# Moving a group's finish and projection into the next group's attention, with the next maxima running ahead

### What does this kernel compute?

```python
x = x + tanh(g_xattn[0]) * xattn0(layernorm(x), ctx)
x = x + tanh(g_ffn[0]) * quantised_ffn(layernorm(x))
# 16 heads of 8, 512 queries, 154 context rows, 4 batches
q, k, v = x @ w_q + b_q, ctx @ w_k + b_k, ctx @ w_v + b_v
x = x + tanh(g_xattn[1]) * ((softmax(q k^T * scale) v) @ w_o + b_o)
# 4 experts, each token goes to its best two, 4 batches
for e in experts:
    xg = tokens of this batch that chose e            # 1 to 4 tiles of 128
    q, k, v = xg @ wq[e] + bq[e], ...
    y = (softmax(0.5 * q k^T, masked) v) @ wo[e] + bo[e]
    out[tokens] += w_tok * y
x = x + tanh(g_ffn[1]) * out
```

### Which lines change?

`finish` and `project_out` of a group are called from inside the next group's `attend` on TensorE, at steps 2 and 4 (0 and 1 for one-tile groups), and use bank 5; after the last group of a stage they are called by themselves. The scores for the next maxima are issued at 4/3 of the former rate, so they end after three quarters of the steps, and where the next group has the same size `turn_maxima` is called two steps later, still inside the attention, into bank 2. ScalarE's attention is written out without its loop, and takes its two copies (`keep_tokens`, `keep_maxima`) in between the exponentials. VectorE adds the last output after the first quarter of the heads' maxima.

```diff
+        def last_output(tq):
+            return (0, 1) if tq == 1 else (2, 4)
+
+        def turn_step(tq, tk):
+            n = 4 * tk * shape_of(tq)[1]
+            x = (3 * n + 3) // 4 + 2
+            return x if x < n - 1 else None
...
# TensorE
-            def attend(g, tq, tk, after=None):
+            def attend(g, tq, tk, after=None, finish_last=None, project_last=None):
...
+                same = after is not None and after[1] == tq
+                f_at, p_at = last_output(tq)
+                t_at = turn_step(tq, tk) if same else None
...
-                    if x == SB - 1:
-                        pe.wait_ge(x_added, groups + 1)
+                    if x == SB - 2:
+                        pe.wait_ge(t_free, pe.snap(n_t) + 2)
...
                     if m == 0:
-                        pe.wait_ge(v4_full, groups + 1)
+                        pe.wait_ge(v4_full, begun + 1)
+                    if cp == 1 and kt == 0:
+                        wait_count(pe, x_added, n_g, 1)
...
                 for x in range(len(steps)):
                     scores(x)
-                    while y * len(steps) < (x + 1) * len(m_steps):
+                    if finish_last and x == f_at:
+                        finish_last()
+                    if project_last and x == p_at:
+                        project_last()
+                    while (same or x >= p_at) and y < len(m_steps) and 3 * y * len(steps) < 4 * (x + 1) * len(m_steps):
                         c, qt, i = m_steps[y]
                         max_bank(before_m, y, m_at, c, qt, i, after[3], after[2])
                         y += 1
                     m, i = steps[x]
                     if m and i == min(2, banks - 1):
                         av(m - 1)
+                    if x == t_at:
+                        turn_maxima()
...
             def turn_out(tq):
                 pe.wait_ge(o_free, pe.snap(n_c) + 2)
-                wait_count(pe, u_kept, n_g, 1)
-                wait_count(pe, x_added, n_g, 1)
...
-                attend(b, TB, 2, None if last else (b + 1, TB, 256, 2))
+                attend(b, TB, 2, None if last else (b + 1, TB, 256, 2), finish_last, project_last)
                 turn_out(TB)
                 if not last:
-                    pe.wait_ge(m_free, pe.snap(n_m) + 2)
-                    turn_maxima()
                     with pe.If(b < B - 3):
                         context_prepare()
-                finish(b, TB, False)
-                project_out(b, False)
...
             def expert_prepare(which):
+                wait_count(pe, nms_full, n_nm)
...
                 turn_out(v)
-                pe.wait_ge(m_free, pe.snap(n_m) + 2)
-                turn_maxima()
+                if last or turn_step(v, v) is None:
+                    turn_maxima()
                 with pe.If(this < NG - 3):
                     expert_prepare(group_at((this + 3) % NG))
-                finish(this, v, True)
-                project_out(pe.snap(group_at(this) % E), True)
+                pe.reg_mov(t_last, v)
+                pe.reg_mov(e_last, pe.snap(group_at(this) % E))
...
# ScalarE
                 wait_count(act, t_full, a_t, 1)
-                if loops == 1:
-                    one_pass(0)
-                else:
-                    with act.Fori(0, loops, 1) as it:
-                        one_pass(it * blocks)
+                x = 0
+                for m in range(4 * tk):
+                    for i in range(banks):
+                        act.wait_ge(s_full, act.snap(a_s) + (x + 1))
+                        if i == 0:
+                            act.wait_ge(av_done, act.snap(a_mac) + (m + 1))
+                        nc.scalar.activation(PB[m % 2][:, i * hp * N:(i + 1) * hp * N], s_bank[x % SB][:, 0:hp * N], ACT.Exp)\
+                            .then_inc(s_free, 1)
+                        if x == last_output(tq)[0]:
+                            keep_last()
+                        if m and m % tk == 0 and i == min(2, banks - 1):
+                            keep_output(m // tk - 1)
+                        if x == turn_step(tq, tk):
+                            keep_next()
+                        x += 1
+                keep_output(3)
...
# VectorE
-            def maxima(w, n, mh):
+            def maxima(w, n, mh, then=None):
...
-                    with dve.Fori(0, 4, 1) as c:
+                    def heads(c):
                         with dve.Fori(0, w, 1) as q:
...
+                    heads(0)
+                    if then:
+                        then()
+                    with dve.Fori(1, 4, 1) as c:
+                        heads(c)
...
-                add_out(batch, gates[:, 3:4])
+                dve.nop()
+            add_last()
```

More of the change, by code:

```diff
@@ L339, in shape_of @@
             hp = {1: 4, 2: 2, 3: 1, 4: 1}[tq]
-            blocks = 4 if tq == 1 else 2
-            return hp, 4 // hp, P * tq, blocks, 4 // blocks
+            return hp, 4 // hp, P * tq
+        def last_output(tq):
[4 more added lines that the diff above has]
+            return x if x < n - 1 else None
         def max_shape(tq):
@@ L761, in _ @@
             n_c = counter(pe, "n_c")
+            n_a = counter(pe, "n_a")
             n_t = counter(pe, "n_t")
@@ L789, in maxima @@
                     pe.reg_add(n_m, n_m, len(steps))
-            def attend(g, tq, tk, after=None):
-                hp, banks, N = shape_of(tq)[:3]
+            def attend(g, tq, tk, after=None, finish_last=None, project_last=None):
+                hp, banks, N = shape_of(tq)
                 at = pe.snap((g * S) % HS, min_val=0, max_val=HS - S)
@@ L801, in attend @@
                 before_m = pe.snap(n_m)
-                groups = pe.snap(n_g)
+                begun = pe.snap(n_a)
+                same = after is not None and after[1] == tq
+                f_at, p_at = last_output(tq)
+                t_at = turn_step(tq, tk) if same else None
                 def scores(x):
@@ L840, in attend @@
                         av(m - 1)
+                    if x == t_at:
+                        turn_maxima()
                 av(4 * tk - 1)
+                pe.reg_add(n_a, n_a, 1)
                 pe.reg_add(n_s, n_s, len(steps))
@@ L861, in turn_maxima @@
                 for q in range(TB):
-                    t = nc.tensor.transpose(bank[0][:, :].bitcast(BF16)[0:3 * H, q * P:(q + 1) * P],
+                    t = nc.tensor.transpose(bank[2][:, :].bitcast(BF16)[0:3 * H, q * P:(q + 1) * P],
                                             nm[:, q, :, :].rearrange("p r h -> p (r h)"), identb[:, 0, :])
@@ L889, in _, with context_prepare @@
             pe.wait_ge(c_k_kept, 4)
-            def context_prepare():
+            def context_prepare(turned=True):
+                if turned:
+                    wait_count(pe, nms_full, n_nm)
                 pe.reg_add(n_x, n_x, 1)
@@ L898, in context_prepare, with finish @@
                 nc.tensor.matmul(bank[1][:, :], Wqk[:, 0, :], xT, start=True, stop=True).then_inc(q_full, 1)
-            def finish(g, tq, expert):
+            def finish(tq, expert):
                 if expert:
@@ L906, in finish @@
                     for q in range(tq):
-                        t = nc.tensor.matmul(bank[6][:, :], ON[:, q, :], GT[:, q, :], start=(q == 0), stop=(q == tq - 1))
+                        t = nc.tensor.matmul(bank[5][:, :], ON[:, q, :], GT[:, q, :], start=(q == 0), stop=(q == tq - 1))
                 else:
@@ L910, in finish @@
                     for q in range(tq):
-                        t = nc.tensor.transpose(bank[6][:, q * P:(q + 1) * P], ON[:, q, :], ident[:, :])
+                        t = nc.tensor.transpose(bank[5][:, q * P:(q + 1) * P], ON[:, q, :], ident[:, :])
                 t.then_inc(u_full, 1)
@@ L918, in project_out @@
                     w = Wo[:, bass.ds(e, 1), :].rearrange("p e d -> p (e d)") if expert else cWo[:, :]
-                    t = nc.tensor.matmul(bank[7][:, i * D:(i + 1) * D], Usb[:, i * P:(i + 1) * P], w, start=True, stop=expert)
+                    t = nc.tensor.matmul(bank[5][:, i * D:(i + 1) * D], Usb[:, i * P:(i + 1) * P], w, start=True, stop=expert)
                     if not expert:
-                        t = nc.tensor.matmul(bank[7][:, i * D:(i + 1) * D], ones[0:1, :], cBo[:, :], start=False, stop=True)
+                        t = nc.tensor.matmul(bank[5][:, i * D:(i + 1) * D], ones[0:1, :], cBo[:, :], start=False, stop=True)
                 t.then_inc(y_full, 1)
-            context_prepare()
+            context_prepare(False)
             wait_count(pe, q_kept, n_x)
-            context_prepare()
+            context_prepare(False)
             ready(1)
@@ L940, in context, with finish_last, project_last @@
                 pe.reg_add(n_b, n_b, 1)
-                attend(b, TB, 2, None if last else (b + 1, TB, 256, 2))
+                def finish_last():
+                    if last:
+                        finish(TB, False)
+                    else:
```

(116 more changed lines are left out.)

### What does the profiler show before the change?

One profiled execution on the slowest core, in us unless ns is written; L12 is line 12 of the kernel. 1 busy time (PEld: TensorE's weight loads), 2 busy tenths in 40 slices (PEclk: granted clock), 3 DMA queues, 4 the chain that ended last, 5 costly groups with the idle time before them and its releaser, 6 DMA issues.

```text
span 1289.1 us, 21685 instructions
## 1 busy us (share of the span) xinstructions
PE 884.1 (69%) x4681; PEld 391.8 (30%) x4729; DVE 685.6 (53%) x1423; ACT 505.6 (39%) x920; POOL 186.4 (14%) x223
## 2 busy tenths in 40 slices
PE   4675207168778755577768887868777878878876
PEld 2452105022332233334434443232323223222212
DVE  6227884166546145534345565646575764756501
ACT  1213831006446522033315453225342554646373
POOL 6000002000100010014223333121302204020010
PEclk9656757558899866669859999589898999999898
DMA  2000000333210100111322224304130402200001
GB/s 71 1 0 1 0 0 7 37 29 34 25 12 0 26 1 9 27 29 25 41 32 32 30 30 43 38 12 46 21 35 7 50 1 34 21 2 0 2 1 35
DMA packets 49492, 27.19 MB, mean 21 GB/s; under 512 B 16757, under 2 KB 49310, under 8 KB 49438
## 3 DMA queue, kind: packets, MB, share of 16 engines
q1 hardware_dynamic: 47989, 26.04, 16.5%
q10 hardware_dynamic: 1449, 0.40, 0.1%
HBM read 5.30 MB, written 1.05 MB: 5 GB/s over the span
## 4 chain that ended last, share of the span: by engine, by line
PE 49%; DVE 16%; issue 14%; ACT 7%; DVEq 5%; DMA 3%; SPq 2%; POOLq 1%; ACTq 1%; POOL 0%; another core or an unknown queue 0%
PE bank L826 11%; PE bank L773 10%; DVE arena L1526 8%; PE bank L813 7%; PE bank L1014 4%; DMA KS<-arena 3%; PE bank L907 2%; ACT arena L1250 2%; PE bank L742 2%; PE bank L855 2%; PE bank L919 2%; DVEq L1526 2%; DVE arena L1337 1%; PE bank L1026 1%; SPq L385 1%
## 5 line engine op out<-in xcount | busy, mean ns | idle before, releaser
L1526 DVE TENSOR_REDUCE arena<-bank 128x512 f32 (+1 forms) x580 | 371.3, 667 | 157.1 <-PE bank L773 143.0
L1250 ACT ACTIVATE arena<-bank 128x512 f32<-128x512 f32 (+1 forms) x580 | 306.2, 585 | 182.1 <-PE bank L813 163.0
L773 PE MATMUL bank<-KS,QS 125*128 x848 | 245.3, 342 | 109.0 <-DVE arena L1526 80.7
L813 PE MATMUL bank<-QS,KS 128*128 (+1 forms) x690 | 215.2, 354 | 38.9 <-ACT arena L1250 29.4
L826 PE MATMUL bank<-arena 128*9 128x512 f32 (+3 forms) x1440 | 160.0, 522 | 7.9 <-ACT arena L1250 7.6
L773 PEld LDWEIGHTS bank<-KS,QS 125*128 x848 | 85.0, 100 | 240.1 <-issue 212.2
L813 PEld LDWEIGHTS bank<-QS,KS 128*128 (+1 forms) x720 | 66.1, 99 | 209.0 <-issue 165.2
L1014 PE MATMUL bank<-arena 128*128 128x512 bf16 x176 | 62.7, 529 | 24.5 <-issue 24.5
L1241 ACT COPY arena<-bank 128x512 f32 (+3 forms) x80 | 35.2, 441 | 102.7 <-PE bank L826 102.6
L556 POOL COPY arena<-arena 128x576 f32 (+1 forms) x20 | 13.9, 694 | 414.0 <-PE bank L826 404.8
L1566 DVE RECIPROCAL arena<-bank 128x16 f32<-128x16 f32 x53 | 13.4, 253 | 94.5 <-PE bank L855 93.5
(11 more groups left out here) (250 smaller groups left out, 1008.7 us busy)
## 6 DMA issues: line engine op xcount, KB each, us to landing
QS<-arena SPq DMA_DIRECT2D x48, 128.0 KB
KS<-arena SPq DMA_DIRECT2D x24, 128.0 KB
QS<-arena SPq DMA_DIRECT2D x30, 64.0 KB
KS<-arena SPq DMA_DIRECT2D x30, 64.0 KB
QS<-arena SPq DMA_DIRECT2D x12, 96.0 KB
KS<-arena SPq DMA_DIRECT2D x12, 96.0 KB
Wraw<-in_L_ffn_wq_dram SPq DMA_DIRECT2D x17, 64.0 KB, 1.9
Wraw<-in_L_ffn_wk_dram SPq DMA_DIRECT2D x17, 64.0 KB, 1.9
```

The source lines that it names most:

```text
L773: t = nc.tensor.matmul(bank[2 + y % 2][:, j * n:(j + 1) * n], QS[0:MAXR, bass.ds(at + (h * HS + qt * P), P)], KS[0:MAXR, bass.ds(at + h * ...
L813: t = nc.tensor.matmul(s_bank[x % SB][:, jj * N:(jj + 1) * N], KS[:, bass.ds(at + (h * HS + kt * P), P)], QS[:, bass.ds(at + h * HS, N)], ...
L1250: nc.scalar.activation(PB[m % 2][:, i * hp * N:(i + 1) * hp * N], s_bank[x % SB][:, 0:hp * N], ACT.Exp)\
L1526: nc.vector.tensor_reduce(mrun[:, bass.ds(at, mh)], bank[2 + y % 2][:, 0:mh * n].rearrange("p (j k) -> p j k", j=mh), AX.X, ALU.max).then_ ...
```

### How fast was the old version?

| | us |
|---|---|
| median of 3 runs (lowest, highest) | 1293.91 (1292.53, 1295.3) |
| profiled execution, its own time | 1290.78 |
| its span in the profile | 1289.1 |
| TensorE busy (matmul) | 884.1 |
| VectorE busy | 685.6 |
| ScalarE busy | 505.6 |
| GpSimd busy | 186.4 |
| VectorE line 1526, 580 maxima | 371.3 busy, 157.1 idle before |
| ScalarE line 1250, 580 exponentials | 306.2 busy, 182.1 idle before |
| TensorE line 773, scores for the maxima | 245.3 busy, 109.0 idle before |
| VectorE line 1566, 53 reciprocals (one a tile) | 13.4 busy, 94.5 idle before |

### Faster or slower?

Run time went up by 7.1%.

The changed kernel takes 1384.28 us (median of 4 runs, 1381.83 to 1386.35) against 1293.22 us: a ratio of 1.0714, 95% interval 1.0677 to 1.075, or about 91 us more. The profiled execution took 1381.83 us, its span is 1380.0 us, the mean granted clock 0.818.

A forecast was written before the change was run, and what follows sets the result against it. VectorE was taken to set the pace where maxima run, ScalarE elsewhere. The terms -19 - 52 - 8 - 20 + 28 + 44 gave -27 us, so 1266 us, between 1238 and 1302.

The forecast's parts named there:

- loop of ScalarE: ScalarE's loop over halves of the attention vanishes; its turning point once held TensorE 2.76 us; estimated saving 20 us over all groups.
- the charge for inserted work: Inside the attention, inserted finish and projection delay maxima that VectorE needs; 28 us given back of 71 us saved between groups.
- the 52 us forecast for these groups: Between the fifteen expert groups, finish and projection removed at an estimated 3.5 us each, saving 52 us.
- The 40%: Share of the 71 us charged back inside the attention, 28 us, because TensorE has little slack there.
- ScalarE's wait of 5.69 us: Between groups, where the finish runs slowly, ScalarE waits 5.69 us for it alone; named with the removed work.
- That VectorE sets the pace: Where the next maxima run, VectorE paces: 3.52 us per four steps in a four-tile group; without maxima ScalarE, 2.45 us.
- The maxima ahead: In the attention, three quarters of steps become VectorE-bound, the last runs bare: 6.3 us more per four-tile group, 44 us altogether.
- the turn of the maxima: Between the groups, the turn of the maxima, 0.6 us each, goes away: about 8 us saved.
- The strongest way to be slower: Every inserted step stops VectorE for its full length, 71 us back, and the loop gives only 10 us: +26 us, 1320 us.

### Why was the prediction wrong?

The main cause: the change pays twice, and the two losses add up. On top of a kernel with the rest of the change (1279.05 us), inserting the finish and projection into the attention cost 49.5 us, and running the maxima ahead cost 52.4 us; with both it took 1384.28 us, 105 us more. The prediction had a gain of 43 us for the first and a loss of 36 us for the second, and so, with 20 us for a loop of ScalarE that goes away, 1266 us.

**The step that failed** is the charge for inserted work: 71 us were taken away between the attentions, and 28 us, "about 40%", given back inside. Far more than that came back. In the expert groups, with the maxima at their former rate, the insertion took 28 us from the time between the attentions (234.1 to 206.3 us) and added 73 us to the attentions, 53 of them from a group's first scores to its first values product (70.7 to 123.7 us). With the maxima running ahead it took 48 us (220.6 to 172.6 us) and added 98 us. So the 52 us forecast for these groups were taken away at most, and inside came back at least twice what had gone. The 40% was a guess about slack that no row had shown. Three things stood in its place:

- The arithmetic was not hidden; only TensorE's wait for ScalarE's copy between finish and projection was, 16.2 us falling to 3.2 us. With the arithmetic almost all left out, the kernel with the work between the groups got 23.0 us faster, the one with the work inserted 47.1 us. The inserted finish is busy for 57.1 us instead of 36.4 us, much of it at the lower clock: a four-tile finish took 6.4 us at a granted clock of 0.57 (a mix of the two levels, 1.2 and 2.4 GHz) after a stretch in which TensorE was busy for 1.52 of 4.20 us, and 3.7 us at 1.00, the upper level, behind a preparation in which TensorE was busy for 3.82 of 4.20 us. The Trainium skill, in "TensorE: Matmul & The Clock Gate", Part 1, says that the default state is throttled and that activity releases the throttle; the trace agrees, with 0.57 and 1.00 here. The trace before had a sign of it: its four four-tile finishes, all between the groups, took 3.60 us behind a preparation, and 3.69, 5.61 and 5.70 us with none ahead of them.

```profile
1071.70 3.60 PE L907 MATMUL bank<-arena 128*128 128x512 f32 x8
...
1217.00 5.61 PE L907 MATMUL bank<-arena 128*128 128x512 f32 x8 [0.65 <-DVE arena L1571]
```

  The prediction named ScalarE's wait of 5.69 us for the finish of 5.61 us as a saving, and did not ask whether the finish would be as slow at its new place.
- The work had been covering a wait. The last products of a preparation need VectorE before the next attention may begin, and finish and projection ran over that time. Moved away, they leave TensorE waiting 19.2 us for the prepared values, where it had waited 1.7 us; the wait is the same with the arithmetic cut (19.3 us). That much of the forecast saving was never there.
- Ahead of the inserted finish TensorE has 8.8 us of gaps in which it waits for nothing that the profile shows. The branches that choose the last group's size stand there, but that they are the cause was not tried. With the arithmetic of the expert groups almost all left out, the insertion still cost 25.4 us, some 17 in the expert groups and 7 in the contexts, whose arithmetic was whole.

**That VectorE sets the pace** where maxima run held: its reductions stood still for 6.15 us during one inserted finish. But the inference that this is why the insertion costs was too narrow. Put into the last quarter of the steps, where VectorE has no maxima left, the kernel took 1387.35 us: there ScalarE sets the pace, and it stood still for 3.16 us during a finish. The attentions of the expert groups did get 16 us shorter that way, but the time between them got 19 us longer, mostly by a copy for which TensorE waited 28.4 us instead of 11.6, and ahead of which ScalarE had longer gaps without a wait that the profile shows. In neither stretch had TensorE the slack to feed the pace-setter and do several us of other work in one piece.

**The maxima ahead** were right in mechanism and near in size. A four-tile group was to go from 56.3 to 62.6 us, 6.3 more; with this part alone the span of such a group grew by 7 to 10 us against the kernel with neither part (76.7 to 83.8 in one, 76.1 to 86.3 in another). Over all, 36 us were expected (44 us, less 8 us for the turn of the maxima) and 52.4 measured. Sending them faster cannot make VectorE faster where it is the limit; it only moves a stretch without maxima, in which VectorE idles 11.57 us in one piece, to the end.

**The loop of ScalarE** was put at 20 us; all of the change but its two main parts, the loop among it, gained 15 us, nearly all in the contexts; over the expert groups it gained nothing (700.7 and 701.4 us). There ScalarE, with its attention written out, stood still for 24.1 us ahead of three copies in the preparation without a wait that the profile shows, and the transfers of instructions had grown from 0.14 to 0.78 MB; the sum had no term for this. That the one caused the other was not tried.

**The strongest way to be slower** was priced at 1320 us, with every inserted step paying its full length. It had the right direction and was too low by 64 us, because work moved to another place was taken to last as long there and to leave nothing uncovered behind it. **A row was also misread:** the finish of 2.74 us named as that of a four-tile group has six records, two a tile, and so belongs to a group of three tiles; a four-tile finish takes 3.60 us in the same trace. That is under 1 us a group and not what decided.

Left open: what part of the lost clock follows from the gaps ahead of the finish and what from the thinner work around them, and what the order of VectorE's addition to the residual costs by itself. Neither was tried, and with the arithmetic of the contexts cut nothing was run.

### What carries over to other kernels?

Before moving work from between two stages into one of them, ask which engine sets the pace there and how long it can go without the engine that does the work: with two buffers ahead of a 0.67 us reduction, a piece of 3 to 6 us stopped the pace-setter at both places that were tried, and arithmetic worth 23.0 us between the stages cost 47.1 us inside one. Look at what the work covers where it is now; a wait that no row shows may appear when it leaves. And do not let a producer run ahead of a consumer that is already the limit: it leaves the consumer idle at the end and does nothing for it before.

### What did the runs show that was not expected?

The same finish, 74 records on the same operands, was 36.4 us busy between the groups and 57.1 us among the first scores of an attention; for one four-tile finish the granted clock was 1.00 and 0.57. The gaps marked "issue" ahead of it, behind a chain of conditions on a register, were 0.15 to 2.25 us each, in one kernel 8.8 us in 16 gaps. And the two costs, though they share the head of the same attentions, added up within 3 us.
